# A gated mixture between two attentions: its input kept as one fp32 tile, and its products in plain fp32

### What does this kernel compute?

```python
x = x + attn_a(layernorm(x))
x = x + ffn(layernorm(x))          # the first mixture
x = x + attn_b(layernorm(x))
x = x + ffn(layernorm(x))          # the second mixture

def ffn(x):
    x = transpose(x, (1, 0, 2))
    x_prev = pad(x, ((0, 0), (1, 0), (0, 0)))[:, :l]
    x = silu(x_prev * conv_w[:, 0] + x * conv_w[:, 1])
    q = silu(x @ Wq);  k = x @ Wk;  v = x @ Wv;  g = x @ Wg
    q, k = rotary(q), rotary(k)
    scores = softmax(einsum('bhld,hdr->bhlr', v, router_w))
    onehot = one_hot(argmax(scores))                 # 2 experts
    norm = 1 / cumsum(onehot)                        # where > 0
    qk = einsum('bhld,bhmd->bhlm', q_exp, k_exp) * HDK ** (-0.5) * tril
    o = einsum('bhlm,bhmd->bhld', qk, v)             # 16 heads of 16
    o = (o - mean(o)) / sqrt(var(o) + EPS)
    return transpose((silu(g) * o) @ Wout, (1, 0, 2))
```

### What was edited?

In the first mixture silu is written once, in fp32, to one tile `C`, straight from ScalarE and no longer by way of PSUM. The steps `low0` and `low1` and the copy to `C_hi` are gone. Each product is one plain fp32 matmul for each half of the contraction, with the weights read from `raw`, as they were loaded and prepared; the split of these weights at the end of attention A is gone too. The second mixture still has its products split. The order of the first mixture's parts is new, its last chunk's `turn` and `out` use banks 2 and 3 like the other chunks, and the twelve idle transposes before its last `turn` are gone.

```diff
 MIX_ORDER = {
     0: (
-        "xn_dve 0", "xn_act 0", "norm 0", "norm 1", "tap 0", "conv0 0", "xn_act 1", "silu0 0", "conv1 0",
-        "xn_dve 1", "silu1 0", "tap 1", "low0 0", "xn_act 2", "low1 0", "conv0 1", "conv1 1", "low0 1",
-        "silu0 1", "gate_silu 0", "xn_dve 2", "gates 0", "silu1 1", "sign 0", "qk0 0", "low1 1", "count 0",
...
+        "xn_dve 0", "xn_act 0", "tap 0", "xn_act 1", "conv0 0", "xn_dve 1", "silu0 0", "silu1 0", "xn_act 2",
+        "tap 1", "norm 0", "norm 1", "gate_silu 0", "conv1 0", "gates 0", "silu0 1", "conv1 1", "xn_dve 2",
+        "silu1 1", "conv0 1", "qk0 0", "kv0 0", "sign 0", "kv2 0", "between 0", "prob 0", "kv3 0", "qk3 0",
...
 IDLE_TURNS = {
-    ("m_norm", 0): 18, ("m_norm", 1): 24, ("m_turn", 0, 3): 12, ("m_turn", 1, 3): 60,
+    ("m_norm", 0): 18, ("m_norm", 1): 24, ("m_turn", 1, 3): 60,
...
-            if n == UNITS_A + 1:
-                do("m_split", 0, i)
...
-                for n in ("C_hi", "C_lo"):
-                    m[n] = al(n, [P, 3, KT, SEQ], F32R)
+                m["C"] = al("C", [P, 3, KT, SEQ])
...
             if w == 0:
-                return [mix_of[0][n][:, c % 3, kt, l * P:(l + 1) * P] for n in ("C_hi", "C_lo")]
+                return mix_of[0]["C"][:, c % 3, kt, l * P:(l + 1) * P]
...
-                    take((step, *k, half), half if k[1] == 3 else 2 + half, y_kept, *k, half)
+                    take((step, *k, half), 2 + half, y_kept, *k, half)
...
             def columns(w, c, l, a, z, k, at=0):
                 for kt in range(KT):
+                    if w == 0:
+                        last = e.matmul(bank[k][:, at:at + z - a], mix_in(w, c, l, kt), mix_cols(raw, a, z)[:, kt, :],
+                                        start=(kt == 0), stop=(kt == KT - 1))
+                        continue
                     last = three_pass(bank[k][:, at:at + z - a], *mix_in(w, c, l, kt), mix_cols(OP_hi, a, z)[:, kt, :],
                                       mix_cols(OP_lo, a, z)[:, kt, :], kt == 0, kt == KT - 1)
                 return last
...
                 elif step in ("m_silu0", "m_silu1"):
                     w, c = k
                     f = int(step[-1])
-                    kb = bank_of[("m_norm", w, c, f)][0]
                     q.wait_ge(*convolved.after(w, c, f))
-                    e.activation(bank[kb][:, :], M["conv"][:, f, :], ACT.Silu).then_inc(silued.next(w, c, f), 1)
                     if c >= 3:
                         q.wait_ge(*gates_made.after(w, c - 3, 3))
                         for m_ in range(BATCH):
                             q.wait_ge(*kv_made.after("v", w, c - 3, m_))
-                    q.wait_ge(*silued.after(w, c, f))
-                    copy(M["C_hi"][:, c % 3, f, :], bank[kb][:, :]).then_inc(c_high.next(w, c, f), 1)
+                    e.activation(M["C"][:, c % 3, f, :], M["conv"][:, f, :], ACT.Silu).then_inc(silued.next(w, c, f), 1)
...
-                elif step in ("m_low0", "m_low1"):
-                    w, c = k
-                    f = int(step[-1])
-                    kb = bank_of[("m_norm", w, c, f)][0]
-                    q.wait_ge(*c_high.after(w, c, f))
-                    remainder(M["C_lo"][:, c % 3, f, :], bank[kb][:, :], M["C_hi"][:, c % 3, f, :]).then_inc(
-                        c_low.next(w, c, f), 1)
...
```

More of the change, by code:

```diff
@@ L703, in hybrid_program @@
                 for f in range(KT):
-                    take((step, *k, f), f, c_low, *k, f)
+                    take((step, *k, f), f, convolved, *k, f)
                     mix_turned.expect(*k, f)
@@ L712, in hybrid_program @@
                 silued.expect(*k, int(step[-1]))
-                c_high.expect(*k, int(step[-1]))
-            elif step in ("m_low0", "m_low1"):
-                c_low.expect(*k, int(step[-1]))
             elif step in ("m_gates", "m_gates_last"):
@@ L778, in hybrid_program @@
                 for half in range(2):
-                    take((step, *k, half), half if k[1] == 3 else 2 + half, m_x_added, *k, half)
+                    take((step, *k, half), 2 + half, m_x_added, *k, half)
                     m_out_made.expect(*k, half)
@@ L913, in _ @@
                     q.wait_ge(*x_added.after(*LAST_A))
-                    q.wait_ge(*mix_split.after(0, PIECES - 1))
                     e.dma_start(wsrc[:, :, 0, :], wqa).then_inc(dma_bw, 16)
@@ L988, in wait_for_input @@
                     for f in range(KT):
-                        q.wait_ge(*c_low.after(w, c, f))
+                        q.wait_ge(*silued.after(w, c, f))
             e.wait_ge(dma_ident, 16)
@@ L1344, in _ @@
                     q.wait_ge(*keys_made.after(0, 3))
[L1345 to L1348, removed]
+                    q.wait_ge(*scored[1].after(UNITS_B - 1, TPB - 1))
                     copy(OP_hi[:, words], raw[:, words]).then_inc(mix_high.next(w, part), 1)
```

### Where does the old version spend its time?

How to read it: one execution, slowest core, us unless ns; L and a number is a source line. 1 busy time by engine, 2 the same in 40 slices (tenths; PEclk the granted TensorE clock), 3 DMA queues, 4 the chain that set the end, 5 groups by cost and what they waited for, 6 DMA issues and landing times.

```text
span 1296.0 us, 23547 instructions
## 1 busy us (share of the span) xinstructions
PE 1229.5 (95%) x8048; PEld 1081.2 (83%) x8048; DVE 941.1 (73%) x2851; ACT 858.3 (66%) x2450; POOL 623.3 (48%) x686
## 2 busy tenths in 40 slices
PE   4899999999999999999998897999999999999897
PEld 3789999999999999999887886788888878877796
DVE  6776666666666666666676697788888888887685
ACT  3666666666666666666555752678878878888462
POOL 1734525335253352532333353566657657676354
PEclk8999999999999999999999998999999999999999
DMA  4000000100000000010002112000000000000001
GB/s 149 1 33 2 34 1 1 34 1 34 1 2 33 2 33 2 1 34 1 2 1 69 43 42 65 19 1 20 1 1 19 2 1 20 2 1 1 1 17 49
DMA packets 17591, 25.06 MB, mean 19 GB/s; under 512 B 6208, under 2 KB 13504, under 8 KB 16576
## 3 DMA queue, kind: packets, MB, share of 16 engines
q1 hardware_dynamic: 17472, 23.55, 6.0%
HBM read 19.09 MB, written 2.10 MB: 16 GB/s over the span
## 4 chain that ended last, share of the span: by engine, by line
PE 80%; DVE 10%; ACT 6%; issue 2%; POOL 1%; DMA 0%; POOLq 0%; DVEq 0%; ACTq 0%
PE bank L959 19%; PE bank L961 19%; PE bank L960 18%; PE bank L975 9%; PE bank L1236 5%; PE bank L1136 1%; DVE xn L1552 1%; DVE stats L1544 1%; DVE bank L1622 1%; PE bank L1052 1%; PE bank L1030 1%; PE bank L970 1%; PE bank L1196 1%; PE bank L1209 1%; PE bank L1197 1%
## 5 line engine op out<-in xcount | busy, mean ns | idle before, releaser
L2009 POOL TENSOR_TENSOR a_probs<-a_probs,a_rinv 128x128 f32<-128x128 f32 (+3 forms) x256 | 184.7, 722 | 394.2 <-DVE a_rinv L1629 394.1
L1622 DVE CUSTOM_DVE_ANT_0 bank<-bank,mask 128x128 f32<-128x128 f32 (+3 forms) x512 | 249.2, 487 | 43.7 <-PE bank L961 41.6
L1310 ACT ACTIVATE a_probs<-bank,a_negmax 128x128 f32<-128x128 f32 (+3 forms) x256 | 135.3, 529 | 168.6 <-DVE a_negmax L1622 168.6
L2009 POOL TENSOR_TENSOR b_probs<-b_probs,b_rinv 128x256 f32<-128x256 f32 (+2 forms) x192 | 158.7, 837 | 109.4 <-DVE b_rinv L1629 104.7
L1310 ACT ACTIVATE b_probs<-bank,b_negmax 128x128 f32<-128x128 f32 (+3 forms) x256 | 136.8, 534 | 20.4 <-DVE b_negmax L1622 18.2
L1258 ACT ACTIVATE a_PTh<-bank 128x384 fp32r<-128x384 f32 (+2 forms) x256 | 105.3, 411 | 26.6 <-PE bank L975 26.4
L1556 DVE TENSOR_TENSOR a_PTl<-bank,a_PTh 128x384 fp32r<-128x384 f32 (+2 forms) x256 | 115.9, 454 | 9.1 <-ACT a_PTh L1258 0.5
L975 PE MATMUL bank<-ident_f,a_probs 128*128 128x128 f32 x640 | 112.0, 274 | 7.3 <-DVE a_PTl L1556 7.2
L1258 ACT ACTIVATE b_PT<-bank 128x256 f32<-128x256 f32 (+3 forms) x256 | 98.3, 441 | 24.5 <-PE bank L975 24.5
L959 PE MATMUL bank<-OP_hi,a_W_hi 128*128 128x512 f32 x256 | 107.3, 419 | 4.0 <-DVE a_Vl L1556 2.5
L961 PE MATMUL bank<-OP_hi,a_W_lo 128*128 128x512 f32 x256 | 102.5, 400 | 0.0
(11 more groups left out here) (211 smaller groups left out, 4004.2 us busy)
## 6 DMA issues: line engine op xcount, KB each, us to landing
raw<-wa SPq DMA_DIRECT2D x7, 1024.0 KB, 4.8
X<-x SPq DMA_DIRECT2D x4, 512.0 KB, 7.0
b_wo<-wout_b SPq DMA_DIRECT2D x4, 512.0 KB, 4.4
out<-X SPq DMA_DIRECT2D x16, 128.0 KB, 1.8
raw<-wa SPq DMA_DIRECT2D x4, 256.0 KB, 5.7
b_qbt<-wqb_t SPq DMA_DIRECT2D x8, 128.0 KB, 2.7
b_wqraw<-wqb_pe SPq DMA_DIRECT2D x8, 128.0 KB, 4.7
OP_hi<-OP_hi SPq DMA_DIRECT2D x8, 128.0 KB, 2.3
```

The costliest lines, as they stand in the source:

```text
L1310: e.activation(probs_of(w, n, i), bank[kb][:, 0:cols], ACT.Exp, bias=negmax[:, n % 8, i:i + 1], scale=-1.0, accum_out=rowsum[:, n % 8, i:i ...
L1622: e.tensor_tensor_reduce(s_ap, s_ap, mask[:, SEQ - cols:SEQ], (-SCALE_A, -SCALE_B)[w], 3.0e38, ALU.add, ALU.min, (a_negmax, b_negmax)[w][: ...
L2009: e.tensor_tensor(pr, pr, (a_rinv, b_rinv)[w][:, n % 8, i:i + 1].to_broadcast([P, cols]), ALU.mult).then_inc(normed[w].next(n, i), 1)
```

### What were the times without the change?

| | before |
|---|---|
| time, median of 3 runs | 1299.62 us (1298.26 to 1300.32) |
| profiled execution, its own time | 1297.81 us |
| its span in the trace | 1296.0 us |
| PE / DVE / ACT / POOL busy | 1229.5 / 941.1 / 858.3 / 623.3 us |
| share of the span | 95% / 73% / 66% / 48% |
| mean granted TensorE clock | 0.986 |

### Faster or slower?

New time over old: 1.0022, so close to no change.

The changed kernel takes 1302.62 us (median of 20 runs, 1298.24 to 1304.1) against 1299.1 us for the kernel before (20 runs, 1297.55 to 1300.32). The ratio is 1.0022, with a 95% interval of 1.0013 to 1.003: slower by 0.2%, where 0.8% faster had been forecast. The profiled execution of the changed kernel has a span of 1300.2 us, 4.2 us more than the one of before.

The account below looks back on a forecast made before the run. TensorE was taken to set the pace from 716 to 775 us, with VectorE taking over after the change. Savings of 10 + 2 - 1 = 11 us gave 1288.5 us, between 1281 and 1296, with 0.88 for faster.

Parts of the forecast that it names:

- sixteen plain fp32 products in 3.62 us, 0.22 us each: Price for TensorE in the first mixture: a 256-column plain fp32 product at 0.22 us, against 0.36 for three split passes.
- the 17 us less: TensorE's products in the first mixture: 44 us split against 27 us plain fp32, nearly all the saving on the path.
- VectorE takes over and leaves about 10 us: From 716 to 775 us: VectorE keeps about 44.5 us of work, at nine tenths busy 49 us for 59, 10 saved.
- The products begin 2 us earlier: Start of the first mixture's products: no wait for copy and remainder, 1.3 us, and both silus early; 2 us saved.
- The last 28 us shrink by nothing and may grow by 1 us without the idle turns: End of the first mixture: chains of small steps save nothing; at clock 0.88 without twelve idle turns, perhaps 1 us lost.
- The other side, half clock in the middle with TensorE in gaps, near 1304 us: Mid-mixture: TensorE with gaps falls to half clock, fp32 products cost 54 us for 44, ending near 1304; slower had 0.05.

### Why was the prediction wrong?

**The main cause.** The forecast was 1288.5 us and faster; the kernel takes 1302.62 us against 1299.1 us. The cause is that a plain fp32 product costs TensorE more than three split passes: in one and the same order the mixture's products took 53.4 us plain and 45.4 us split, 1.18 times as much, where the forecast had it at 0.6 times. TensorE was the engine that held the mixture, so 8 us were added on the path instead of 17 taken off it, and an earlier start and fewer waits gave half of them back. Plain fp32 products and the unsplit silu put alone into the old order took 1302.66 us, which is the whole loss.

**The step that failed: sixteen plain fp32 products in 3.62 us, 0.22 us each.** These were sixteen records of eight matmuls. A plain fp32 matmul stands in the trace as two records, each listed with all its columns; 256 columns thus cost 0.43 us and not 0.22. The code could have told: the output product's loops make 8 matmuls for one chunk, and the mixture's four chunks 32, where the trace counted 64 records. So the forecast's 27 us of plain products were 53.4, while its 44 us for the split ones were nearly right (45.4); the 17 us less became 8 us more. On wide products alone the ratio is larger: the same 5,760 columns in the same order took 9.76 us plain and 7.96 us split, 1.23 times. The Trainium skill, page FP8 and Floating Point Precision, section TensorE Precision Notes, says that true FP32 takes four passes through the array. The trace agrees: one fp32r pass of 256 columns steps by 0.12 us, and a plain fp32 product of that width by 0.43 us, 3.7 of them, though it shows as two records.

**VectorE takes over and leaves about 10 us: its work was sized rightly, but with the true price it did not take over.** VectorE was to keep 44.5 us of work in the stretch from 716 to 775 us and had 45.2. It did not become the limit, since TensorE was busy 58.4 of 59 us. With half of the products left out, so that the rest cost about what the forecast had charged for all, the kernel took 1290.41 us, VectorE was busy 53.2 of 59 us, and TensorE waited for it.

**The products begin 2 us earlier: right.** 714.14 us for 716.1. With plain fp32 in the old order the balance closes: 8.0 us of price, less 2.4 us of earlier start, less 1.8 us of waits that fell away, make 3.8 us, and the end of the products was measured 3.9 us later. The forecast had no term for those waits among the products.

**The last 28 us shrink by nothing and may grow by 1 us without the idle turns: half right.** The granted clock was 0.89 there, as before. But the new order made two waits of TensorE, 3.4 and 4.0 us, each followed in the profile by a stretch at 1.2 GHz in place of 2.4, where the kernel before had one such wait, of 5.0 us. Transposes that nobody reads, put into both, kept the clock at 2.4 GHz and brought the changed kernel from 1302.62 to 1299.38 us. The idle turns that the change took out were not the cause: with them in place plain fp32 in the old order lost just as much (1302.66 us). Put back into the changed kernel, on the bank that it uses, they came after the wait, and it took 1303.63 us.

**The other side, half clock in the middle with TensorE in gaps, near 1304 us: not what happened.** The middle was at full clock, 1.00 from 716 to 775 us, because the products were dearer and left next to no gaps (58.4 of 59 us busy). That its time lies near the measured one is luck. The half clock itself was a sound fear: with half of the products left out TensorE had gaps and the granted clock was 0.88 in that stretch, yet the kernel took 1290.41 us.

**Price or clock?** Both kernels of the old order, split and plain, were also run with 40 transposes that nobody reads in TensorE's one long wait. The plain one was then 3.6 us later at the same point, with full clock in the mixture up to there in both. Their medians are 1299.32 us split and 1303.41 us plain, of which some is clock; at the same mean clock plain is about 3.5 us dearer (at 0.988, one plain execution of 1302.69 us against six split ones of 1298.67 to 1299.59 us). So the price is shown without the clock, and what is left of it behind the earlier start and the fewer waits is of the size of the loss. The new order is worth something against it, which the median of the changed kernel hides: at a mean clock of 0.992, plain fp32 took 1297.86 to 1298.23 us in the new order and 1299.48 to 1299.89 us in the old, the one with one or both of its waits filled, the other with its one: about 1.6 us apart. Filling both waits gave 2.3 us (by the ratios) to 3.2 us (by the medians), so the half-clock stretches behind them had taken that gain.

Not settled is what decides between the two groups of times of the changed kernel (five executions near 1298.5 us at a mean clock of 0.990, fifteen near 1302.9 us at 0.983 to 0.987). No profile of the changed kernel fell into the faster group, but one of a close relative did, with the last wait alone filled (1298.23 us): there the products behind the unfilled first wait, 3.35 us, ran at full clock and took 1.13 us, where the changed kernel's took 2.07 us behind a wait of 3.36 us. So the clock does not always fall behind such a wait. Nor was the kernel before run without any half-clock stretch; filling its one wait moved the stretch on and gained nothing.

### What carries over to other kernels?

Before the price of an instruction is taken from a count of records, the count is held against the loops of the code; here a plain fp32 matmul was two records, and three fp32r passes were the cheaper way in a stage that TensorE holds. A change that frees other engines is paid for at the engine that is full, and only what that engine no longer waits for, at the start or in between, comes off the bill. Filler transposes must go to a bank that is free when the wait begins; on a held bank they wait along with what they are to bridge. Where two kernels each run at several mean clocks, they are compared at the same one.

### What did the runs show of the hardware?

- A plain fp32 matmul of 128x128 weights is recorded twice, with a step of 0.216 us for 256 columns per record (16 in 3.46 us) at full clock; an fp32r pass of the same width steps by 0.118 us, one of 128 columns by 0.11 us. A transpose of fp32 data is recorded once (24 in the code, x24 in the trace).
- Behind waits of TensorE of 3.4, 4.0 and 5.0 us its granted clock was half (0.50), and eight fp32 output products then took up to 5.93 us for 3.62. Behind the same wait of 3.35 us another execution stayed at full clock. Filling one such wait can leave the loss as it is and only move it on: in the kernel before from 785 us to 795 us, with no gain in the time (1299.32 us against 1299.16 us).
- The same program gave two groups of times 4 us apart, with mean clocks of 0.990 and of 0.983 to 0.987.
